# Three early weight gathers issued later in the queue, and a routing mask computed in pieces over two tiles

## The chip, the cores and the metric

One Trainium2 chip, all 8 cores; each core runs the same program on its own 2048 tokens. The metric is the device time of the slowest core in microseconds, the median over runs.

## What is computed

```python
# attention: linear attention with a per-head gate, 16 heads of 64
q = feature_map(x @ Wq.T * SCALE); k = feature_map(x @ Wk.T)     # elu + 1
gate = sigmoid(x @ Wg.T + bg)
S = g_t * S + k_t (outer) v_t;  y_t = q_t @ S                     # scan over tokens
x = layernorm(x + y @ Wo.T)
# feed-forward: a shared expert and the best 2 of 8 experts of each token
probs = sigmoid(x @ Wr.T + rb)
scores, idx = top_k(probs, 2)
cw = sum of one_hot(idx) * scores
out = expert(x, shared) + sum over e of cw[e] * expert(x, e)      # silu(x Wg.T) * (x Wu.T) @ Wd.T
x = layernorm(x + out)
```

The model width is 1024, the width of an expert 2048; x has 16384 tokens. Weights come as float32 and are cast to bfloat16 on their way into SBUF.

## The kernel before

A core goes through four stages.

**Look-back and attention.** After a pass over the tokens of the core before (for the initial state) come 16 tiles of 128 tokens, `for i in range(NT)`, with `g, j = i // 4, i % 4`. TensorE projects k, q and v, transposes, multiplies (scores, L690 and L692), updates the state (`state`), and projects the tile before (`oproj`). VectorE applies the feature map and the gates, copies the transposed k (`kt`, L1235), masks the scores (L1242), adds the residual of the tile before and takes its statistics (`residual`), updates the state (`state_update`) and normalises (`apply_ln`, L1125) the tile two back, which TensorE then transposes (`x1_transpose`, L599). All engines run orders written out by hand and meet by semaphores.

**Routing.** For each group of four tiles the router's logits stand in `lgw`; `route_mask(g)` finds the best two experts of each token by 14 small dependent operations of VectorE and writes `msk`; `ranks(g)` multiplies `msk` by a triangle and by ones on TensorE (L612, L613); `route_rank(g)` copies the two products and `route_run(g)` adds the running counts by eight small dependent operations. For the first three groups all of this happens in tile 4 (g + 1) + 2, that is, tiles 6, 10 and 14; for the fourth in the shared expert's stage.

**Shared expert, first half of the tokens.** 16 steps `it`, then the down products. Tables for the blocks are computed beside it (`tables`).

**Expert blocks.** The tokens of each expert are cut into 23 blocks, `for b in range(NBLK)`: in each group of three a big one (256 tokens), a small one (128) and a big one, and two big ones at the end. The weights of one expert are six "pairs" of 2 MB in bfloat16 (4 MB in float32). Pairs 0 to 3 hold gate and up weights, 4 and 5 the down weights. A block's gate/up part takes pairs 0 to 3 in order, 4 steps of `it` on each (`gate_up`, L736), and its down part pairs 4 and 5 (`down_part`, L747).

POOL issues the pairs as indirect DMAs (`gather_pair(b, s)`, L430), all in one queue of its DMA, with the gathers of the blocks' x rows (`gather_x`, L421) between. If block b has the expert of the block before, its indices lie out of bounds and nothing is moved, but the gather is issued and its semaphore counted all the same. Pairs 3 to 5 have one buffer each. Pairs 0 to 2 have two (`ring` and `spare`), which change with each group of three blocks; so these pairs of the next group's first block can be gathered ahead. `AHEAD` says where: `(b % 3, s): [(nb, ns)]` puts the gather of pair ns of block b + nb behind the gather of pair s of block b. Where b + nb is past the last block, a pair of the shared expert is loaded instead. Each gather first waits until its buffer was last read (`pair_free`): for pairs 0 to 3 the end of the fourth step on it in the block that used the buffer last, for pair 4 and 5 the end of the down part on it.

**Shared expert, second half, and the final sum**, with the rows of both experts of a token gathered from HBM, the normalisation and the stores.

Of the kernel before, what the change touches and what calls it, by code (L numbers as in the profile page):

```python
# [41 lines left out]
SLOT = [0] + [_g % 2 for _g in GRP] + [0]  # L42
NSP = 3
HST = 256
AHEAD = {(1, 1): [(2, 0)], (1, 2): [(2, 1)], (2, 1): [(1, 2)]}
XCOL = []
for _kind, _j in ORDER:
    XCOL.append(_j * (BIG // 128) if _kind == "b" else NBIG * (BIG // 128) + _j * (SMALL // 128))
# [25 lines left out]
def build_program():  # L74
# [36 lines left out]
    def cfs(name):  # L111
        a, n = CF_AT[name]
        return cf[:, a:a + n]
# [116 lines left out]
    with stack:  # L230
# [268 lines left out]
        def _(te):  # L499
# [94 lines left out]
            def x1_transpose(i):  # L594
                te.wait_ge(s_x1, i + 1)
                if i > 0:
                    te.wait_ge(s_x1tf, 2 * i)
                for k in range(8):
                    mm = te.transpose(bank(6 + k // 4, (k % 4) * 128, (k % 4 + 1) * 128),  # L599
                                      xfs(i)[:, k * 128:(k + 1) * 128], idf)  # L600
                mm.then_inc(s_x1t, 1)
# [8 lines left out]
            def ranks(g):  # L610
                te.wait_ge(s_mask, g + 1)
                te.matmul(bank(5, 192, 224), strib, msk[:], start=True, stop=True)  # L612
                te.matmul(bank(5, 224, 256), onesb, msk[:], start=True, stop=True).then_inc(s_rkmm, 1)  # L613
# [17 lines left out]
            for i in range(NT):  # L631
                g, j = i // 4, i % 4
# [42 lines left out]
                if j == 1 and g < 3:  # L675
                    te.wait_ge(s_xb[g + 1], 16)
                    gates(xbsrc(g + 1), s_mg_mm)
                if j == 2 and g >= 1:
                    ranks(g - 1)
                te.wait_ge(s_kte, i + 1)  # L680
                te.wait_ge(s_qte, i + 1)
                if i >= 2:
# [15 lines left out]
                te.wait_ge(s_vev, 2 * i + 2)  # L698
                if j == 1 and g < 3:
                    te.wait_ge(s_gz, 4 + g + 2)  # L700
                if j == 2 and g >= 1:
                    te.wait_ge(s_rkrd, g)
                state(khat[:], vtok, 5, s_smm)
                te.wait_ge(s_sb, i + 1)
                te.wait_ge(s_ae, 4 * i + 2)
# [82 lines left out]
            for it in range(16):  # L788
                if it == 0:
                    te.wait_ge(s_xbt, 8)  # L790
                gate_up(0, it, 2 * it, 512, shrhs(0), 2)
                if it == 1:
                    x1_transpose(15)
                if it == 2:
                    te.wait_ge(s_lg, 15)
                    logits(15)
                if it == 4:
                    te.wait_ge(s_lg, 16)
                    ranks(3)
            te.wait_ge(s_rkrd, 4)  # L800
            te.wait_ge(s_oh, 1)
# [215 lines left out]
        def _(ve):  # L1017
            nv = 0

            def local(inst):  # L1020
                nonlocal nv
                inst.then_inc(s_vl, 1)
                nv += 1

            def settle():
                ve.wait_ge(s_vl, nv)
# [133 lines left out]
            def route_mask(g):  # L1160
                ve.wait_ge(s_re, g + 1)
                s, a, o = rt[:, 0:32], rt[:, 32:64], rt[:, 64:68]
                p1, p2 = oh1[:, 32 * g:32 * g + 32], oh2[:, 32 * g:32 * g + 32]
                local(ve.tensor_scalar(a, rex[:], 1.0, None, ALU.add))
                settle()
                local(ve.reciprocal(s, a))
                settle()
                for k, ph in ((0, p1), (1, p2)):
                    cc = c12[:, 16 * k + 4 * g:16 * k + 4 * g + 4]
                    local(ve.reduce_max(cc, v3(s, 4), axis=AXX))  # L1170
                    settle()
                    local(ve.tensor_tensor(v3(a, 4), v3(s, 4), per_head(cc, 8), ALU.is_equal))
                    settle()
                    local(ve.tensor_tensor(a, a, cfs("pref"), ALU.mult))
                    settle()
                    local(ve.reduce_max(o, v3(a, 4), axis=AXX))
                    settle()
                    local(ve.tensor_tensor(v3(ph, 4), v3(a, 4), per_head(o, 8), ALU.is_equal))
                    settle()
                    if k == 0:  # L1180
                        local(ve.scalar_tensor_tensor(s, ph, -2.0, s, ALU.mult, ALU.add))
                        settle()
                ve.tensor_tensor(msk[:], p1, p2, ALU.add).then_inc(s_mask, 1)

            def route_rank(g):
# [16 lines left out]
            def state_update(i):  # L1202
                ve.wait_ge(s_smm, i + 1)
                ve.wait_ge(s_sb, i + 1)
                if i == NT - 1:
# [7 lines left out]
                ve.tensor_tensor(v3(sst[:], 8), v3(stm[:], 8), per_head(gf[:, 8 * (i + 1):8 * (i + 1) + 8], 64),  # L1213
                                 ALU.mult).then_inc(s_s, 1)

            for i in range(NT):
                g, j = i // 4, i % 4
                o = (g % 2) * 64 + j * 16
                if i >= 2:
                    apply_ln(i - 2)  # L1220
                ve.wait_ge(s_gek, g + 1)
                for h in range(2):
                    ve.wait_ge(s_kr, 2 * i + h + 1)
                    phi_gate(khat, h, gek[:, o:o + 16], s_khat)
                if i >= 2:
                    xbt_copy(i - 2)
                for h in range(2):
                    ve.wait_ge(s_qr, 2 * i + h + 1)
                    phi_gate(qhat, h, geq[:, o:o + 16], s_qhat)
                if j == 2 and g < 3:  # L1230
                    main_d(g + 1)
                if i >= 2:
                    add_rb(i - 2)
                ve.wait_ge(s_ktmm, i + 1)
                ve.tensor_copy(kt, bankb(3)).then_inc(s_kte, 1)  # L1235
                if j == 2 and g >= 1:
                    route_mask(g - 1)
                if j == 1 and g < 3:
                    gate_abs(s_mg_mm, g + 2)
                for a in range(4):  # L1240
                    ve.wait_ge(s_amm, 4 * i + a + 1)
                    ve.scalar_tensor_tensor(  # L1242
                        v3(at[:, a * 512:(a + 1) * 512], 4), v3(bank((3, 4, 6, 7)[a]), 4), HUGE,
                        maskb.rearrange("p (one t) -> p one t", one=1).broadcast_to([128, 4, 128]),
                        ALU.min, ALU.mult).then_inc(s_ae, 1)
                if j == 2 and g >= 1:
                    route_rank(g - 1)
                if i > 0:
                    residual(i - 1)
                if j == 2 and g >= 1:  # L1250
                    route_run(g - 1)
                state_update(i)
                if j == 1 and g < 3:
                    main_l(ve, g + 1)
# [183 lines left out]
            for it in range(16):  # L1438
                for half in range(2):
                    up_mul(2 * it + half, 512, hbuf[:, it * 1024 + half * 512:it * 1024 + (half + 1) * 512])  # L1440
                    if it > 4 and half == 0:
                        next(tab, None)
                if it == 1:
                    xbt_copy(15)
                if it == 2:
                    add_rb(15)
                if it == 3:
                    route_mask(3)
                if it == 4:
                    route_rank(3)  # L1450
                    route_run(3)
                if it > 4:
                    next(tab, None)
# [184 lines left out]
```

## Time and profile before

| | |
|---|---|
| median of 3 runs | 1797.2 us (1796.62, 1797.2, 1805.1) |
| profiled execution, its own time | 1804.15 us |
| its span on the slowest core (core 5) | 1802.6 us |
| spans of cores 0 to 7 | 1748.5, 1780.0, 1765.7, 1796.3, 1775.5, 1802.6, 1755.1, 1787.8 us |
| mean granted clock of TensorE, cores 0 to 7 | 0.984, 0.977, 0.982, 0.973, 0.975, 0.971, 0.980, 0.968 |
| TensorE matmul busy, core 5 | 1650.2 us, 92% |
| VectorE, ScalarE, POOL busy, core 5 | 666.9, 421.0, 249.3 us |
| attention tiles, core 5 | until about 519.7 us |
| expert blocks, core 5 | 693.1 to 1611.9 us |

All times of rows are microseconds from the start of the core's span, if not marked ns. A block of the profile names the line, the engine, the operation and the tiles, output first. A value in square brackets is the idle time of the engine ahead of the instruction and what ended it.

### The profile page before, as it was taken

What the parts mean: (1) busy time and instruction counts of PE and PEld (TensorE: products, weight loads), DVE (VectorE), ACT (ScalarE), POOL (GpSimd) and SP (SyncE); (2) the same over time, 40 slices, a digit from 0 to 9 for tenths busy, and PEclk for the clock granted to TensorE, in tenths of its full rate; (3) what the DMA queues carried; (4) which work ended last, traced back from release to release, by engine and by line L of the source; (5) the groups of instructions that cost most, each with busy time, mean ns of one, the idle gap of its engine ahead of it and who ended that gap; (6) DMA issues with size and microseconds to landing.
All of it is one profiled execution on the core that took longest, in us unless ns stands there. A gap on an engine that the chain in (4) does not pass through costs nothing.

```text
span 1802.6 us, 34860 instructions; the slowest of 8 cores (1748.5 to 1802.6 us)
## 1 busy us (share of the span) xinstructions
PE 1650.2 (92%) x13024; PEld 1059.0 (59%) x13024; DVE 666.9 (37%) x1322; ACT 421.0 (23%) x907; POOL 249.3 (14%) x273
## 2 busy tenths in 40 slices
PE   5999998989889999899797997997979989999896
PEld 2444554545444447677675775776758767764342
DVE  2445767676734412122121211221212112214676
ACT  2233454444422101111111111111111111211100
POOL 2000000000000001212112122121121221103232
PEclk9999999989989999999899999999999989999998
DMA  9955111111196856939769399396792984999974
GB/s 157 183 84 95 60 60 59 60 57 63 48 155 118 137 123 130 186 65 184 138 110 186 75 170 186 74 189 121 120 187 64 176 179 76 184 206 235 301 233 164
DMA packets 61538, 243.33 MB, mean 135 GB/s; under 512 B 17536, under 2 KB 21760, under 8 KB 54976
## 3 DMA queue, kind: packets, MB, share of 16 engines
q0 software_dynamic: 41360, 169.67, 54.6%
q1 hardware_dynamic: 20016, 71.43, 10.9%
q8 instruction: 111, 1.82, 0.4%
q14 instruction: 51, 0.42, 0.1%
HBM read 713.41 MB, written 47.71 MB: 422 GB/s over the span
## 4 chain that ended last, share of the span: by engine, by line
PE 69%; DMA 18%; DVE 6%; issue 4%; ACT 1%; POOL 1%; DVEq 0%; SPq 0%; ACTq 0%; POOLq 0%
PE PS L736 38%; DMA ring<-WALL,idxw 13%; PE PS L747 13%; PE PS L505 10%; PE PS L624 4%; DMA xp<-XPW 2%; DMA OUT<-xf 2%; PE PS L606 1%; PE PS L599 1%; DMA x1tf<-SA 1%; PE PS L775 1%; DVE bst L1154 1%; PE PS L690 0%; DMA xf<-X1F 0%; DVE sst L1213 0%
## 5 line engine op out<-in xcount | busy, mean ns | idle before, releaser
L736 PE MATMUL PS<-xgt,ring 128*128 128x256 bf16 (+1 forms) x3776 | 367.8, 262 | 63.3 <-DMA ring<-WALL,idxw 59.7
L1265 DVE TENSOR_TENSOR hbuf<-sg,PS 128x256 bf16<-128x256 bf16 (+2 forms) x432 | 184.2, 426 | 568.9 <-PE PS L736 555.0
L736 PEld LDWEIGHTS PS<-xgt,ring 128*128 128x128 bf16 x3776 | 332.0, 101 | 96.2 <-issue 64.8
L747 PE MATMUL PS<-ring,hbuf 128*128 128x512 bf16 x1760 | 384.1, 379 | 1.8 <-DVE xf L1474 1.8
L966 ACT ACTIVATE sg<-PS 128x256 bf16<-128x256 f32 (+2 forms) x432 | 167.3, 388 | 642.7 <-PE PS L736 575.1
L747 PEld LDWEIGHTS PS<-ring,hbuf 128*128 128x128 bf16 x1760 | 171.8, 98 | 204.4 <-issue 2.2
L736 PE MATMUL PS<-xb,ring 128*128 128x512 bf16 x1024 | 223.5, 381 | 6.9 <-DVE hbuf L1265 5.8
L736 PE MATMUL PS<-xgt,spare 128*128 128x256 bf16 (+1 forms) x2112 | 203.7, 258 | 6.3 <-DMA spare<-WALL,idxw 6.3
L430 POOL DMA_INDIRECT ring<-WALL,idxw x105 | 104.2, 993 | 749.7 <-PE PS L736 389.3
L736 PEld LDWEIGHTS PS<-xgt,spare 128*128 128x128 bf16 x2112 | 182.6, 98 | 26.4 <-issue 6.7
L736 PEld LDWEIGHTS PS<-xb,ring 128*128 128x128 bf16 x1024 | 100.1, 98 | 129.0 <-issue 10.5
L1502 DVE COPY xf<-PS 128x512 f32<-128x512 f32 x39 | 27.0, 691 | 249.9 <-PE PS L747 249.9
L1012 ACT ACTIVATE xf<-PS 128x512 f32<-128x512 f32 x39 | 23.3, 597 | 264.1 <-PE PS L747 264.1
L414 POOL DMA_DIRECT2D ring<-WSH x12 | 9.3, 780 | 527.6 <-PE PS L505 483.0
L857 ACT ACTIVATE eu<-PS 128x512 bf16<-128x512 f32 x96 | 58.9, 613 | 47.1 <-PE PS L505 47.1
L624 PE MATMUL PS<-wo,v 128*128 128x512 bf16 x256 | 65.4, 414 | 0.0
L505 PE MATMUL PS<-wk,xp 128*128 128x512 bf16 x256 | 59.2, 391 | 6.6 <-DMA wk<-WK 6.5
L505 PE MATMUL PS<-wq,xb 128*128 128x512 bf16 x256 | 60.8, 382 | 0.0
L505 PE MATMUL PS<-wv,xb 128*128 128x512 bf16 x256 | 60.5, 379 | 0.0
L505 PE MATMUL PS<-wk,xb 128*128 128x512 bf16 x256 | 59.7, 387 | 0.0
L858 ACT ACTIVATE eu<-PS 128x512 bf16<-128x512 f32 x96 | 59.1, 616 | 0.0
L505 PE MATMUL PS<-wv,xp 128*128 128x512 bf16 x256 | 57.5, 379 | 0.8 <-DMA wv<-WV 0.8
(215 smaller groups left out, 1202.2 us busy)
## 6 DMA issues: line engine op xcount, KB each, us to landing
ring<-WSH POOLq DMA_DIRECT2D x12, 2048.0 KB, 29.5
YS<-xf SPq DMA_DIRECT2D x39, 512.0 KB, 18.3
xf<-XR SPq DMA_DIRECT2D x16, 512.0 KB, 3.9
X1F<-xf SPq DMA_DIRECT2D x16, 512.0 KB, 2.6
xf<-X1F SPq DMA_DIRECT2D x16, 512.0 KB, 5.8
OUT<-xf SPq DMA_DIRECT2D x16, 512.0 KB, 7.3
xp<-XPW POOLq DMA_DIRECT2D x4, 1024.0 KB, 44.3
xb<-XW POOLq DMA_DIRECT2D x4, 1024.0 KB, 89.0
```

The source lines that it names most:

```text
L430: gp.indirect_dma_start(out=pair_buf(b + 1, s)[:], out_offset=None, in_=WALL[:], in_offset=bass.IndirectOffsetOnAxis(idxw[:, col:col + 1], 0),
L505: mm = te.matmul(out, xsrc(k), slab[:, k * 512:(k + 1) * 512], start=(k == 0), stop=(k == 7))
L599: mm = te.transpose(bank(6 + k // 4, (k % 4) * 128, (k % 4 + 1) * 128), xfs(i)[:, k * 128:(k + 1) * 128], idf)
L624: mm = te.matmul(pbank(i + 1, 6 + h), ytb[:, k * 128:(k + 1) * 128], wo[h][:, k * 512:(k + 1) * 512], start=(k == 0), stop=(k == 7))
L736: mm = te.matmul(bank(2 * up + c % 2, 0, n), pair_buf(seq, q)[:, up * 4096 + k * 512 + ii * 128:up * 4096 + k * 512 + (ii + 1) * 128], rhs ...
L747: mm = te.matmul(bank(4 + 2 * (c % 2) + oh), hbuf[:, ki * hst + c * 128:ki * hst + c * 128 + 128], ring[s][:, w0:w0 + 512], start=(ki == 0 ...
L857: local(sc.activation(e, src, AF.Exp, scale=scale))
L858: sc.activation(r, src, AF.Relu, scale=scale).then_inc(sig, 1)
L966: sc.activation(sg[:, (m % 2) * 512:(m % 2) * 512 + n], bank(m % 2, 0, n), AF.Silu).then_inc(s_sg, 1)
L1012: sc.activation(xfs(u)[:, 0:512], bank(4 + 2 * (c % 2)), AF.Copy).then_inc(s_ya, 1)
L1265: ve.tensor_tensor(hout, sg[:, (m % 2) * 512:(m % 2) * 512 + n], bank(2 + m % 2, 0, n), ALU.mult).then_inc(s_h, 1)
L1502: ve.tensor_copy(xfs(u)[:, 512:1024], bank(5 + 2 * (c % 2))).then_inc(s_yv, 1)
```

## The change

The gathers of the three early pairs move back in POOL's order: pair 0 of block b + 2 from behind pair 1 to behind pair 3 of block b (b % 3 == 1), pair 1 of block b + 2 from behind pair 2 to behind pair 5, and pair 2 of block b + 1 from behind pair 1 to behind pair 3 (b % 3 == 2). For the last blocks the same holds for the first two pairs of the shared expert.

`route_mask` becomes a generator with five stops. In a tile with j == 2 its first three pieces run behind the copy of `kt`, behind the masking of the scores and behind the residual; in the tile with j == 3 the fourth and the fifth piece at the first two of these places, and the last addition behind the residual. Ahead of that addition VectorE waits until the copies of the ranks of the group before are done. `ranks`, `route_rank` and `route_run` of a group move two tiles back, to tiles 8 and 12, and for the third group into step 1 of the shared expert's stage.

```diff
-AHEAD = {(1, 1): [(2, 0)], (1, 2): [(2, 1)], (2, 1): [(1, 2)]}
+AHEAD = {(1, 3): [(2, 0)], (1, 5): [(2, 1)], (2, 3): [(1, 2)]}
...
# TensorE, tile loop
-                if j == 2 and g >= 1:
-                    ranks(g - 1)
+                if j == 0 and g >= 2:
+                    ranks(g - 2)
...
-                if j == 2 and g >= 1:
-                    te.wait_ge(s_rkrd, g)
+                if j == 0 and g >= 2:
+                    te.wait_ge(s_rkrd, g - 1)
...
# TensorE, shared stage
                 if it == 1:
                     x1_transpose(15)
+                    te.wait_ge(s_lg, 15)
+                    ranks(2)
                 if it == 2:
-                    te.wait_ge(s_lg, 15)
+                    te.wait_ge(s_rkrd, 3)
                     logits(15)
                 if it == 4:
                     te.wait_ge(s_lg, 16)
+                    te.wait_ge(s_rkrd, 3)
                     ranks(3)
...
# VectorE, route_mask
                 settle()
                 local(ve.reciprocal(s, a))
                 settle()
+                yield
                 for k, ph in ((0, p1), (1, p2)):
                     cc = c12[:, 16 * k + 4 * g:16 * k + 4 * g + 4]
                     local(ve.reduce_max(cc, v3(s, 4), axis=AXX))
                     settle()
                     local(ve.tensor_tensor(v3(a, 4), v3(s, 4), per_head(cc, 8), ALU.is_equal))
                     settle()
+                    yield
...
                     local(ve.tensor_tensor(v3(ph, 4), v3(a, 4), per_head(o, 8), ALU.is_equal))
                     settle()
+                    yield
...
+                if g > 0:
+                    ve.wait_ge(s_rkrd, g)
                 ve.tensor_tensor(msk[:], p1, p2, ALU.add).then_inc(s_mask, 1)
...
# VectorE, tile loop
+            mask = iter(())
...
                 ve.tensor_copy(kt, bankb(3)).then_inc(s_kte, 1)
                 if j == 2 and g >= 1:
-                    route_mask(g - 1)
+                    mask = route_mask(g - 1)
+                if j >= 2:
+                    next(mask, None)
...
-                if j == 2 and g >= 1:
-                    route_rank(g - 1)
+                if j == 0 and g >= 2:
+                    route_rank(g - 2)
+                if j >= 2:
+                    next(mask, None)
                 if i > 0:
                     residual(i - 1)
-                if j == 2 and g >= 1:
-                    route_run(g - 1)
+                if j == 0 and g >= 2:
+                    route_run(g - 2)
+                if j == 3:
+                    for _ in mask:
+                        pass
+                elif j == 2:
+                    next(mask, None)
                 state_update(i)
...
# VectorE, shared stage
                 if it == 1:
                     xbt_copy(15)
+                    route_rank(2)
+                    route_run(2)
...
                 if it == 3:
-                    route_mask(3)
+                    for _ in route_mask(3):
+                        pass
```

## Rows read from the trace of the kernel before

**Rows 1.** The profile page, its first line.

```profile
span 1802.6 us, 34860 instructions; the slowest of 8 cores (1748.5 to 1802.6 us)
```

**Rows 2.** Waits of TensorE, core 5, expert blocks (total, times, longest us).

```profile
PE PS L736 <- DMA ring<-WALL,idxw: 59.7, 9, 9.8
```

**Rows 3.** The same waits on core 0.

```profile
PE PS L736 <- DMA ring<-WALL,idxw: 9.6, 3, 4.4
```

**Rows 4.** Timeline of TensorE in block 4 (start, us, instructions, idle before).

```profile
850.19 7.31 PE L736 MATMUL PS<-xgt,spare 128*128 128x128 bf16 x128
...
873.02 5.31 PE L736 MATMUL PS<-xgt,ring 128*128 128x128 bf16 x64 [9.68 <-DMA ring<-WALL,idxw]
```

**Rows 5.** The chain that ended last, expert blocks (start us, us, what).

```profile
722.46 30.52 DMA ring<-WALL,idxw
...
758.59 6.91 PE PS L747 x32
...
837.30 35.48 DMA ring<-WALL,idxw
...
914.07 13.81 PE PS L747 x64
927.89 15.72 PE PS L736 x144
944.05 12.24 PE PS L736 x112
...
1315.26 36.32 DMA ring<-WALL,idxw
...
1478.13 6.91 PE PS L747 x32
```

**Rows 6.** DMA view (us to landing), issues at 795.1, 815.9, 824.2, 831.6, 854.9.

```profile
ring<-WALL,idxw POOLq DMA_INDIRECT x1, 17.8
...
spare<-WALL,idxw POOLq DMA_INDIRECT x1, 28.3
...
ring<-WALL,idxw POOLq DMA_INDIRECT x1, 33.3
...
ring<-WALL,idxw POOLq DMA_INDIRECT x1, 41.0
...
spare<-WALL,idxw POOLq DMA_INDIRECT x1, 19.9
```

**Rows 7.** The chain that ended last, attention tiles (output projections).

```profile
269.81 3.57 PE PS L624 x16
...
317.71 3.57 PE PS L624 x16
...
359.26 3.57 PE PS L624 x16
...
409.78 3.57 PE PS L624 x16
...
430.16 3.57 PE PS L624 x16
```

**Rows 8.** Timeline of VectorE in tile 6 (five rows) and in a plain tile (two).

```profile
288.27 0.17 DVE L1164 TENSOR_SCALAR rt<-rex 128x32 f32<-128x32 f32 x1
...
292.23 0.19 DVE L1183 TENSOR_TENSOR msk<-oh,oh 128x32 bf16<-128x32 f32 x1
293.62 2.48 DVE L1242 SCALAR_TENSOR_TENSOR w<-PS,cbt 128x512 bf16<-128x512 f32 x4 [1.20 <-PE PS L692]
...
300.92 0.17 DVE L1197 TENSOR_TENSOR rk<-rk,run 128x8 f32<-128x8 f32 x1
...
303.23 0.69 DVE L1208 TENSOR_TENSOR stm<-sst,PS 128x512 f32<-128x512 f32 x1 [0.24 <-DVE run L1199]
...
337.98 2.48 DVE L1242 SCALAR_TENSOR_TENSOR w<-PS,cbt 128x512 bf16<-128x512 f32 x4 [2.26 <-PE PS L692]
...
341.76 0.69 DVE L1151 TENSOR_TENSOR xf<-xf,PS 128x512 f32<-128x512 f32 x1 [0.70 <-PE PS L624]
```

**Rows 9.** Timeline of TensorE at the end of tile 6.

```profile
307.95 1.06 PE L599 MATMUL PS<-cf,xf 128*128 128x128 f32 x8 [2.57 <-DVE xf L1125]
```

## The prediction

> **What bounds the kernel now.** I read the page first [rows 1], for the span (1802.6 us on core 5, the slowest) and the spread over the cores (down to 1748.5 us, on core 0, which runs the same program on other tokens). Then the waits of TensorE by stage. In the expert blocks core 5 waits 59.7 us in 9 places for a gathered weight pair [rows 2], core 0 only 9.6 us [rows 3]: 50.1 us less waiting beside 54.1 us less span. So a stall of TensorE on weight pairs sets the slowest core.
>
> Where it is, the timeline of TensorE around block 4 tells [rows 4]: block 4 is a small one (b % 3 == 1, matmuls of 128 columns), and it stands 9.68 us ahead of the matmuls of pair 3, in `ring`. The chain [rows 5] shows what came so late: the gather of pair 3, issued at 837.30, lands 35.48 us later. On core 5 this gather moves nothing; blocks 3, 4 and 5 belong to one expert and the indices of block 4 lie out of bounds. It lands late because of what is ahead of it in POOL's DMA queue. The DMA view for single issues [rows 6]: the early pair (6, 0), issued at 824.2, lands after 33.3 us (857.5); the early pair (6, 1), issued at 831.6, after 41.0 us (872.6), and these two are real transfers, 15.1 us apart. The empty gather lands at 872.8, 0.2 us behind. The pattern is there in every group of three blocks: the chain has seven such pieces, 30.52 us in the first group and 34.5 to 36.3 us in the six others.
>
> What a group would last without it, from the chain [rows 5]: small down part 6.91; big gate/up 15.72 + 12.24 and 0.44 for each transposed sub-block (944.05 - 927.89 - 15.72), so 28.84 and 28.40; two big down parts of 13.81; small gate/up 256 matmuls at 7.31 us per 128 [rows 4], 14.62, and 0.9 of transposes. Together 107.3 us. From the small down part at 758.59 to that at 1478.13 are six groups in 719.5 us, 119.9 each. Excess 6 x 107.3 = 643.8, so **75.7 us**. The first group adds about **7.7**: pair 3 is issued at 722.46, some 0.7 us after block 0's gate/up ended; 13.81 + 15.5 us after that end block 1's down part could begin, at 751, not at 758.59. In all 83.4 us, which is more than the waits, as the matmuls after a wait run slow: 64 of them take 5.31 us, not 3.65 [rows 4], after 9.68 us of idling; the granted clock of core 5 is the lower one for more of the time than that of core 0 (0.971 and 0.984 in the mean, 1.2 GHz being the lower of the two levels).
>
> In the attention stage a tile lasts 20.38 us (409.78 to 430.16, [rows 7]); a tile with the mask and its follower last 47.90 (269.81 to 317.71) and 50.52 us (359.26 to 409.78), and the third such pair repeats the first to 0.03. Against 40.76 that is 7.14 + 9.76 + 7.11 = **24.0 us** of excess.
>
> **Part 1, the order of the gathers.** New order in block 4: pairs 0, 1, 2, 3, early (6, 0), 4, 5, early (6, 1); in block 5: 0 to 3, early (6, 2), 4, 5. The wait of each (`pair_free`) is unchanged. Removed: pair 3 no longer stands behind two real transfers. It stands behind pair 5 of block 3 only, needed itself for block 3's down part, and lands with pair 0 of block 4, which was issued at 815.9 and landed 28.3 us later, at 844.2 [rows 6]. TensorE wants pair 3 at about 862 (836.6 + 13.81 + three quarters of 14.6 + 0.9). So the whole stall at pairs 2 and 3 goes: -83.4.
>
> What is late next: the early pair (6, 1). It is issued behind pair 5 of block 4, which waits for block 3's last down matmul (836.6 + 13.81 = 850.4), so near 852.4, 20.8 us later than before. But pair (6, 0), issued at 838.6 and started when the queue is free at 844, is still under way until 857.5. An idle queue shows its start-up in the load issued at 795.1: 17.8 us to landing [rows 6] against some 14.3 for one in a full queue (three of them and some 2 us of empty gathers from 812.9 to 857.5), so 3.5 us; 852.4 + 3.5 = 855.9 is before 857.5 and the transfer loses nothing. It lands at 872.6 as now. Behind it come two gathers of x rows and then pair 0 of block 5, which lands at 854.9 + 19.9 = 874.8 [rows 6], 2.0 us after the 872.8 of pair 3. TensorE without a stall wants it 13.81 + 15.5 + 6.91 = 36.2 after the end of block 3's gate/up, which is 0.7 before the issue of pair 3; so 35.5 us after that issue. The new wait is 35.5 (that landing) + 2.0 - 35.5 = 2.0 us; with the six chain pieces (35.48 here, 36.32 the longest [rows 5]) I get 2.0, 2.0, 2.0, 1.0, 2.8 and 1.1, **+10.9**. The first group gets none (30.52 + 2.0 is under 35.5). After a wait of this size the clock may fall; 64 slow matmuls cost 5.31 - 3.65 = 1.7 above, and I take it for half of six: **+5**, between 0 and 10. If the cover of pair (6, 0) were not there, each early load would end at its own start-up (see rival 1).
>
> Hidden: pair (6, 2) starts when (6, 1) ends, ends near 889, and block 6 begins at 927. The empty gathers of pairs 4 and 5 in block 5 fall behind it and are wanted 28 us after 874. In the last blocks the two moved pairs of the shared expert go out after pairs 3 and 5 of block 22; one load with start-up is 17.8 us and a second behind it 14.3, and ahead of the shared stage lie, for the first, block 21's down part and block 22's 28.4 and 13.8, 56 us, and 42 us for the second. POOL's other work (x rows) keeps its place to 1 us. SP's queue is not touched. The gathers' number is unchanged.
>
> Part 1: -83.4 + 10.9 + 5 = -67.5.
>
> **Part 2, the mask in pieces.** Now: 14 dependent VectorE operations run from 288.27 to 292.42, then the ranks' matmuls, and VectorE idles 1.20 us before the masking [rows 8]. In a plain tile VectorE idles 2.26 us at that place and 0.70 us at the second residual add [rows 8]. Eight operations of the running sums take 2.31 us (300.92 to 303.23) and push TensorE, which then waits 2.57 us for the normalised tile [rows 9]. By pieces, at 0.29 us an operation ((292.23 - 288.27) / 13 is 0.30): pieces 1 (0.7) and 4 (0.9) fall into the 2.26 us idle and cost 0. Pieces 2 (0.6) and 5 (0.9) fall ahead of the residual with 0.70 idle behind: 0 and 0.2. Piece 3 (0.9) and the last addition (0.3) lie on the chain residual, state, normalisation: 1:1. So tiles 6, 10, 14 get 0.95 and 7, 11, 15 get 0.5. The rank copies (0.3) hide in the 0.70 idle, the running sums do not: 2.4 us in tiles 8 and 12. The third group's rank goes into the shared stage (it == 1), 2.6 us of VectorE beside 6.9 us of matmuls per `it`: 0. Sum 3 x 0.95 + 3 x 0.5 + 2 x 2.4 = 9.2, and 1 us for one lowered clock after such a wait. **-24.0 + 10.2 = -13.8.** Bounds: if all 4.2 + 2.6 us of work of each group lay on the path, 3 x 4.2 + 2 x 2.6 = 17.8, so -6; if only the running sums did, -19. I take the middle, nearest to the measured idle times.
>
> **Sum.** 1802.6 - 67.5 - 13.8 = 1721.3 span, with the 1.5 us outside it 1722.8. The profiled execution (1804.15) lies 7 us above the median of the runs. As its extra time may be in the waits that vanish, I put the new median a little below: **1720 us**.
>
> **Rivals.**
> 1. *Late early pairs.* If a load's start-up does not overlap the load ahead, (6, 0) lands at 844.2 + 17.8 = 862.0 and (6, 1) at 879.8, and block 5's wait is 9.2 us and not 2.0: 6 x 7.2 = 43 us more, 1763. If only (6, 1) loses it, 875.3, so 2.7 more in each group, 16 us, 1736. Centre 1750 us. For it: the later issue, with a margin of only 1.6 us (855.9 against 857.5). Against: (6, 0) has 5 us of lead, 838.6 against 844.2.
> 2. *Not the order of the queue.* If the empty gather were late by itself and not by what is ahead, part 1 gives nothing and only part 2 is left: 1804 - 14, scaled to the median 1783 us. Against: it lands 0.2 us behind (6, 1). The Trainium skill (DMA: Bandwidth & Descriptors, section "Two DMAs through the same engine are not ordered") says that descriptors of one queue start in order but that completions are not ordered; by that an empty gather could finish ahead of the load before it. The trace has the two 0.2 us apart and in issue order.
> 3. *Contention, the slower side.* Groups of 109 us put the same six loads into less time on all eight cores. The chain from the issue at 795.1 to the landing at 872.6 holds five loads in 77.5 us, and 28.8 us more until the next group's first; to be 0.5% slower than now a group must last some 123 us, so each load 17.4 us and not 14.3. From there it decides: 1810 us. Against: the pieces of the chain keep to 34.5 to 36.3 us over six groups, while the cores drift apart by up to 54 us. The Trainium skill (HBM Reference, section "Specifications") gives two cores 716 GB/s to share, about 358 each; one load reads 4.19 MB in 14.3 us, 293 GB/s, which is below that share, so by this page the loads would not slow down.
>
> **Chances.** Forecast (1705 to 1735) 0.77; rival 1 (1735 to 1765) 0.13; part 2 gains nothing, part 1 as forecast (near 1734) 0.04; rival 2 0.04; rival 3 0.02. Range: from no new wait at all (1706) to the milder half of rival 1, 1704 to 1748. Within 0.5% (about what a measurement tells apart here) 0.03, slower 0.02, faster 0.95.
>
> **What the new profile would show.** Right: no wait of TensorE at pair 2 or 3 of blocks 1, 4, ..., 19; one of 1 to 3 us at pair 0 of blocks 5, 8, ...; groups of 108 to 110.5 us; TensorE's wait for `msk` gone, and 2.4 us more than usual for the normalised tile only in tiles 9 and 13. Wrong: waits over 4 us at block 5's pair 0 (rival 1), the old wait at pair 3 (rival 2), or loads over 15 us each (rival 3); other cores than 5 with a span above it.

## The result, and the profile after

The changed kernel takes 1764.4 us in the median of 4 runs (1757.6 to 1779.5), the kernel before beside it 1796.9 us. The ratio is 0.985 [0.9803, 0.9896]: 1.5% faster. A repetition gave 0.9784 [0.973, 0.9838]. All medians and ratios here are over the fast executions of a kernel; in the others the cores of one die showed a lower granted clock and they took 2 to 15% longer. The forecast was 1720 us, with a range from 1704 to 1748. The direction came true, between a third and a half of the gain did, and the time lies outside the range.

The profiled execution took 1760.0 us. The first line of its page, its line of busy times, and three lines of its costliest groups (after the bar: busy us and mean ns of one, then the idle time just before the group and what ended most of it):

```profile
span 1758.4 us, 34864 instructions; the slowest of 8 cores (1725.3 to 1758.4 us)
...
PE 1649.9 (94%) x13024; PEld 1058.6 (60%) x13024; DVE 665.2 (38%) x1322; ACT 420.5 (24%) x907; POOL 246.6 (14%) x273
...
L736 PE MATMUL PS<-xgt,ring 128*128 128x256 bf16 (+1 forms) x3776 | 364.9, 260 | 16.8 <-issue 9.5
...
L736 PE MATMUL PS<-xb,ring 128*128 128x512 bf16 x1024 | 225.2, 382 | 10.1 <-DVE hbuf L1283 9.0
L736 PE MATMUL PS<-xgt,spare 128*128 128x256 bf16 (+1 forms) x2112 | 211.1, 263 | 10.9 <-issue 6.9
```

"issue" means that the engine waited for nothing that the profile shows. The spans of the cores:

```profile
core 1: 1758.4 us, clock 0.979
...
core 4: 1725.3 us, clock 0.988
core 5: 1740.8 us, clock 0.983
```

The slowest core is now core 1; core 5 [rows 1], on which the whole sum was made, is 61.8 us faster than it was. The waits of TensorE in the expert blocks, core 5 first (total, times, longest us), which answer to [rows 2]:

```profile
PE PS L736 <- issue: 14.0, 7, 4.1
...
PE PS L736 <- DVE hbuf L1283: 3.4, 2, 1.8
...
PE PS L747 <- issue: 2.2, 1, 2.2
...
PE PS L736 <- DMA spare<-WALL,idxw: 1.6, 1, 1.6
```

Core 1, after:

```profile
PE PS L736 <- issue: 16.4, 12, 2.0
...
PE PS L736 <- DVE hbuf L1283: 8.9, 14, 1.0
```

And core 1 before, which I had not read for the forecast:

```profile
PE PS L736 <- DMA ring<-WALL,idxw: 30.8, 7, 9.1
PE PS L736 <- ACT sg L966: 11.1, 12, 1.6
PE PS L736 <- DVE hbuf L1265: 4.6, 9, 2.0
```

The wait for gathered weights fell from 59.7 us to 1.6 on core 5 and from 30.8 to nothing on core 1. But TensorE still stops inside the small blocks. Block 4 on core 5 after, the stretch of [rows 4] (start, us, instructions, idle before):

```profile
838.76 8.20 PE L736 MATMUL PS<-xgt,spare 128*128 128x128 bf16 x144
846.80 1.06 PE L775 MATMUL PS<-cbt,xg 128*128 128x128 bf16 x16
847.69 2.84 PE L736 MATMUL PS<-xgt,spare 128*128 128x128 bf16 x48
850.37 1.67 PE L736 MATMUL PS<-xgt,ring 128*128 128x128 bf16 x27
853.20 2.23 PE L736 MATMUL PS<-xgt,ring 128*128 128x128 bf16 x37 [1.15 <-issue]
855.26 7.07 PE L747 MATMUL PS<-ring,hbuf 128*128 128x512 bf16 x32
863.96 6.27 PE L736 MATMUL PS<-xgt,spare 128*128 128x256 bf16 x56 [1.63 <-DMA spare<-WALL,idxw]
```

Pair 3 no longer stops anything, the new wait at pair 0 of block 5 is there with 1.63 us (2.0 forecast), and a further stop of 1.15 us stands in the middle of pair 3's matmuls, whose weights had all arrived.

Cut at the ends of the down parts, the times of the cores say where the gain came from (us; a group of three blocks seven times; "small" is the sum over the seven small blocks, each from the end of the down part ahead of it to the end of its own):

| core, kernel | attention ends | 7 groups | of these small | last gate/up | after it | end |
|---|---|---|---|---|---|---|
| 5 before | 519.8 | 834.8 | 240.3 | 118.3 | 72.6 | 1802.6 |
| 5 after | 509.7 | 778.4 | 182.1 | 123.7 | 71.9 | 1740.8 |
| 1 before | 522.1 | 817.8 | 223.2 | 114.9 | 68.1 | 1780.0 |
| 1 after | 507.7 | 799.3 | 204.8 | 123.2 | 71.1 | 1758.4 |

Core 5 gained 56.4 us in the groups, where 67.5 were forecast; core 1 gained 18.5. Core 1's small blocks last 29.3 us in the mean, core 5's 26.0; I had taken 22.4 for one without a stall. The last gate/up part, of the shared expert, costs 5.4 us more on core 5 and 8.3 us more on core 1.

Two kinds of stop fill the small blocks. The first is the one above. Block 19 has the longest of core 5:

```profile
1398.60 0.72 PE L736 MATMUL PS<-xgt,ring 128*128 128x128 bf16 x10
1403.44 6.75 PE L736 MATMUL PS<-xgt,ring 128*128 128x128 bf16 x77 [4.12 <-issue]
```

The DMA queues of core 5 in two stretches around it, 1396 to 1401 us and 1401 to 1402.2 (packets, MB, share of 16 engines):

```profile
q0 software_dynamic: 162, 0.70, 100.4%
q1 hardware_dynamic: 76, 0.25, 12.1%
```

```profile
q0 software_dynamic: 15, 0.25, 128.6%
q8 instruction: 1, 0.02, 4.9%
```

A share near 100% means that the weight gathers (q0) keep all 16 engines full. An instruction packet comes at 1401.1 and is through at 1402.1; 1.4 us later TensorE goes on. Every "issue" stop over 0.9 us in a small block of core 5 ends like this, 0.9 to 1.8 us after a packet of this queue: packets end at 961.1, 1068.7, 1184.6, 1292.9, and TensorE goes on at 962.6, 1069.7, 1186.0, 1294.3. The page counts 111 such packets of 16 KB for TensorE's 26,048 instructions, one for some 235, and a small block, 144 matmuls and as many weight loads in 8.20 us, uses so many in 6.7 us. So my reading became: TensorE ran out of instructions, since their packets waited behind weight packets. The other cores bear out the first half of it. All eight run the same program, and on all of them these stops stand at the same ten places in it (after matmul 235 of block 4, 199 of block 7, 208 of block 16, transposes counted) and behind the same packet of the queue (the 53rd, 61st and 86th). There are 41 of over 0.9 us on the eight cores, the longest 5.6 us (core 7, block 1).

The second kind is on the cores of one die, 0 to 3. Block 4 on core 1:

```profile
845.50 0.97 POOL L421 DMA_INDIRECT xg<-XG,idxx  x1 [0.27 <-issue]
846.27 0.28 ACT L969 ACTIVATE sg<-PS 128x128 bf16<-128x128 f32 x1 [3.65 <-remote]
...
846.70 1.01 PE L736 MATMUL PS<-xgt,spare 128*128 128x128 bf16 x8 [1.62 <-issue]
847.83 0.29 DVE L1283 TENSOR_TENSOR hbuf<-sg,PS 128x128 bf16<-128x128 bf16 x1 [3.51 <-remote]
...
848.63 1.00 POOL L430 DMA_INDIRECT spare<-WALL,idxw  x1 [2.16 <-remote]
```

ScalarE, VectorE and POOL pause together for 2 to 3.7 us ("remote": another core, or something that the profile does not know), just as POOL has issued gathers in a row, and TensorE waits for their products. This recurs at the same place in all seven small blocks of core 1. The "issue" of the row at 846.70 belongs to it too: such a stop of 1.6 us stands after matmul 64 of all seven small blocks of this core, 4 to 18 us after the last instruction packet, 11.4 us in all; only the rest of the "issue" waits of core 1 is of the first kind. Cores 4 to 7 have no such pause.

### The profile page after: what moved, and what is told of

It is laid out like the page before. It is cut to its first block, busy times and chain, and to the rows that moved or that the text cites. A ratio compares the mean times of both kernels' runs of the same rounds, so it can differ in the third digit from the quotient of the medians.

```text
span 1758.4 us, 34864 instructions; the slowest of 8 cores (1725.3 to 1758.4 us)
## 1 busy us (share of the span) xinstructions
PE 1649.9 (94%) x13024; PEld 1058.6 (60%) x13024; DVE 665.2 (38%) x1322; ACT 420.5 (24%) x907; POOL 246.6 (14%) x273
## 4 chain that ended last, share of the span: by engine, by line
PE 80%; DVE 6%; DMA 6%; issue 4%; another core or an unknown queue 1%; ACT 1%; POOL 0%; DVEq 0%; ACTq 0%; POOLq 0%; SPq 0%
PE PS L736 41%; PE PS L747 22%; PE PS L505 10%; DMA xp<-XPW 2%; PE PS L624 2%; DMA ya<-YS,idxy 1%; PE PS L606 1%; PE PS L775 1%; PE PS L599 1%; DMA OUT<-xf 1%; DVE w L1253 1%; DMA YS<-xf 1%; DVE bst L1157 1%; DMA xf<-X1F 1%
## 5 line engine op out<-in xcount | busy, mean ns | idle before, releaser
L736 PEld LDWEIGHTS PS<-xgt,ring 128*128 128x128 bf16 x3776 | 327.8, 100 | 50.9 <-issue 19.7
L736 PE MATMUL PS<-xb,ring 128*128 128x512 bf16 x1024 | 225.2, 382 | 10.1 <-DVE hbuf L1283 9.0
L736 PE MATMUL PS<-xgt,spare 128*128 128x256 bf16 (+1 forms) x2112 | 211.1, 263 | 10.9 <-issue 6.9
L736 PEld LDWEIGHTS PS<-xgt,spare 128*128 128x128 bf16 x2112 | 188.5, 101 | 32.3 <-issue 12.7
L624 PE MATMUL PS<-wo,v 128*128 128x512 bf16 x256 | 60.2, 390 | 0.0
```

The costliest lines, as they stand in the source:

```text
L624: mm = te.matmul(pbank(i + 1, 6 + h), ytb[:, k * 128:(k + 1) * 128], wo[h][:, k * 512:(k + 1) * 512], start=(k == 0), stop=(k == 7))
L736: mm = te.matmul(bank(2 * up + c % 2, 0, n), pair_buf(seq, q)[:, up * 4096 + k * 512 + ii * 128:up * 4096 + k * 512 + (ii + 1) * 128], rhs ...
```

## Experiments

Each ratio is to the kernel before on the same chip in the same session, with its 95% interval.

**The changed kernel again.** No edit.

> The changed kernel as it is, on the chip of the three runs beside it. Both theories: ratio to the kernel before 0.980 to 0.990; the median of the cores' shared second stage (block 22's last down matmul to the last down stage's begin) 118 to 124 us.

1764.9 us, ratio 0.9784 [0.973, 0.9838]; cores from 1736.1 to 1762.6 us. The result stands; what two sessions differ by is some 0.7%.

**Each part by itself.** The kernel before with the new order of the gathers only:

```
-AHEAD = {(1, 1): [(2, 0)], (1, 2): [(2, 1)], (2, 1): [(1, 2)]}
+AHEAD = {(1, 3): [(2, 0)], (1, 5): [(2, 1)], (2, 3): [(1, 2)]}
```

> The kernel before with the new order of gathers alone; the mask is made at once, in tiles 6, 10 and 14. Theory A (the stalls on pairs go, and what appears in their place is short stops of the small blocks and a later final stage): attention stage as before (about 519 to 522 us to its end), no wait for pair 3 in the small blocks, span 10 to 14 us above the changed kernel: 1765 to 1775 us, ratio 0.985 to 0.995. Rival B (the order of gathers gains nothing, all of the gain is the mask): 1797 us, ratio 1.00.

1779.5 us, ratio 0.9875 [0.9803, 0.9947]. The attention stage ends at 520 to 524 us as before, the groups take 776 to 802 us, the last gate/up 122 to 128 us. So the late stage's loss comes with the order of the gathers alone.

The changed kernel with the old order (the same line reversed):

> The changed kernel with the old order of gathers. Theory A: attention stage ends 10 to 14 us earlier than before, the waits for pair 3 are all there, 1783 to 1788 us, ratio 0.992 to 0.995. Rival B: as the changed kernel, ratio 0.98 to 0.99. Rival C (an earlier start of the experts is eaten by the transfers): ratio 1.00.

1787.8 us, ratio 0.9921 [0.9881, 0.9961]. The attention stage ends at 508 to 511 us, 8 to 14 us earlier, the last gate/up takes 112 to 117 us, and the small blocks last up to 38 us. The two parts add: 1.25% and 0.8%, and 2.2% together in the same session.

**The shared expert's two early pairs where they were.** Block 22 keeps the old positions:

```
+LAST = {(1, 1): [(2, 0)], (1, 2): [(2, 1)]}
...
-for nb, ns in AHEAD.get((b % 3, s), ()):
+for nb, ns in (LAST if b == NBLK - 1 else AHEAD).get((b % 3, s), ()):
```

> The changed kernel, but in the last block the first two pairs of the shared expert go out where they did before the change (behind pairs 1 and 2 of block 22). Theory A: the final stage's gate and up part is 114 to 118 us as before the change and not 118 to 124, the wait of TensorE for VectorE in it loses 4 to 5 us, and the kernel is 4 to 8 us faster than the changed one. Rival (the final stage is slower because the cores now arrive in it together): no difference, within 2 us.

1766.6 us, ratio 0.9814 [0.9747, 0.9882]. The last gate/up takes 117 to 128 us, no less than in the changed kernel. The idea that these two pairs cause the loss in the last stage fell. (The kernels below that move early pairs or x rows keep block 22 like this as well.)

**No weight traffic.** This kernel leaves out the transfer of all expert weights after block 0: all their indices are out of bounds, and each gather is issued but moves nothing.

```
+local(ve.memset(wix[:, NPAIR:NBLK * NPAIR], FAR))
+settle()
```

> The changed kernel with all gathers of expert weights after block 0 out of bounds: the gathers are issued and counted, but nothing is moved, so every block computes with the first expert's weights (left out: the weight traffic of seven experts and six pairs of the shared one's second half stay as they are). Theory A (the short stops in the small blocks come from weight transfers, which hold up the fetch of instructions and of semaphore updates): every small block lasts 22.3 to 22.8 us on every core, TensorE's waits put down to issue are under 3 us in the expert blocks, seven groups last 749 to 753 us. Rival D (the stops belong to the small matmuls' handshakes with ScalarE and VectorE): small blocks keep 24 to 29 us. For the final stage: if its waits come from all cores arriving in it together, its gate and up part stays at 118 to 127 us.

A single execution, 1751.7 us. Its slowest core is only 8 us below the changed kernel's, but the two dies come apart (two lines of the view of the cores, then the waits of TensorE on core 1 in the expert blocks; core 5 has none at all there):

```profile
core 1: 1750.1 us, clock 0.981
...
core 5: 1708.5 us, clock 0.990
```

```profile
PE PS L736 <- ACT sg L969: 12.6, 7, 2.5
PE PS L736 <- DVE hbuf L1283: 8.4, 11, 1.6
PE PS L736 <- issue: 2.4, 3, 1.6
```

On cores 4 to 7 all but one of the small blocks last 22.1 to 22.4 us and the seven groups 749 to 750; block 4 of core 5 shows what one without a stop looks like:

```profile
830.11 8.20 PE L736 MATMUL PS<-xgt,spare 128*128 128x128 bf16 x144
838.14 1.06 PE L775 MATMUL PS<-cbt,xg 128*128 128x128 bf16 x16
839.04 2.84 PE L736 MATMUL PS<-xgt,spare 128*128 128x128 bf16 x48
841.72 3.74 PE L736 MATMUL PS<-xgt,ring 128*128 128x128 bf16 x64
845.29 7.07 PE L747 MATMUL PS<-ring,hbuf 128*128 128x512 bf16 x32
852.20 13.05 PE L736 MATMUL PS<-xgt,spare 128*128 128x256 bf16 x118
```

On cores 0 to 3 they last 25 to 29 us even so. Both accounts are therefore half true: the stops behind an instruction packet need the weight traffic (none over 0.9 us is left on any core), and the common pause does not. The 2.4 us of "issue" above belong to the pause. The last gate/up still takes 122 to 129 us, so its loss does not come from the experts' weight transfers either.

**No loads beside the small block.** The changed kernel with all three early pairs behind pair 5 of the big block that ends a group (b % 3 == 2), and none inside a small block:

```
-AHEAD = {(1, 3): [(2, 0)], (1, 5): [(2, 1)], (2, 3): [(1, 2)]}
+AHEAD = {(2, 5): [(1, 0), (1, 1), (1, 2)]}
```

> All three early pairs behind the last pair of the block with b % 3 == 2, so that no weights move while the next small block or the end of its predecessor runs, and six loads follow one another in the two big blocks. Theory A: small blocks 22.3 to 23.5 us on all cores from the second group on, no wait at pair 0 of block 5; in exchange pair 5 of the next block is late by 0 to 4 us in each group; groups 108 to 111 us, kernel 0 to 15 us faster than the changed one, ratio to the kernel before 0.97 to 0.98. Rival D: small blocks as in the changed kernel (23 to 29 us), kernel as the changed one or up to 15 us slower.

The profiled execution took 1818.2 us, its cores 1783 to 1817 (the changed kernel: 1725 to 1758). Small blocks last 22.1 us on cores 4 to 7 and 24 to 27 on the others, as after leaving the traffic out. But now the late pairs of the block behind are late for its down part; TensorE's waits on core 5:

```profile
PE PS L748 <- DMA ring<-WALL,idxw: 51.8, 14, 5.8
PE PS L737 <- issue: 0.8, 1, 0.8
```

No stop behind an instruction packet is left on any core here either, with all the weights moving. So the mechanism held and my expected gain did not: the loads need the small block's time, and what can be chosen is where in it they stand.

**A gap between the two loads.** The second early pair goes out in block 5 (behind its pair 1) instead of block 4 (against the kernel of the shared pairs above; the line that reads `LAST` is left out here and below):

```
-AHEAD = {(1, 3): [(2, 0)], (1, 5): [(2, 1)], (2, 3): [(1, 2)]}
+AHEAD = {(1, 3): [(2, 0)], (2, 1): [(1, 1)], (2, 3): [(1, 2)]}
```

> As e3, but the second early pair one place later (behind pair 1 of the block with b % 3 == 2, so behind the empty pairs 0 and 1 of that block). Theory A: the wait of 1 to 2 us at pair 0 of blocks 5, 8, ... goes, the stops in the small blocks stay; kernel 3 to 8 us faster than e3. Rival: the wait moves to pair 2 of the same block or another stop takes its place: within 3 us of e3.

1744.6 us, ratio 0.9665 [0.956, 0.977]; the seven groups take 754 to 762 us on cores 4 to 7. Both accounts had expected the stops in the small blocks to stay; most went. Repeated on another chip:

> The kernel with the second early pair one place later, once more, beside the two below: 1740 to 1752 us, ratio 0.965 to 0.975; small blocks 22.1 to 23.5 us on cores 4 to 7 and 24 to 28 us on cores 0 to 3.

1740.2 us, ratio 0.9722 [0.9685, 0.9759]. Here the pause was on the other die, cores 4 to 7: their small blocks last 24 to 28 us save the first, and those of cores 0 to 3 22.1 to 22.6 us save the first and the last (groups 752 to 756 us). Core 1 in block 4:

```profile
835.83 6.58 PE L737 MATMUL PS<-xgt,spare 128*128 128x128 bf16 x115
842.25 1.06 PE L776 MATMUL PS<-cbt,xg 128*128 128x128 bf16 x16
843.14 2.84 PE L737 MATMUL PS<-xgt,spare 128*128 128x128 bf16 x48
845.82 3.74 PE L737 MATMUL PS<-xgt,ring 128*128 128x128 bf16 x64
849.39 7.07 PE L748 MATMUL PS<-ring,hbuf 128*128 128x512 bf16 x32
856.30 15.88 PE L737 MATMUL PS<-xgt,spare 128*128 128x256 bf16 x144
```

All weights move here, and the stops put down to "issue" are gone from this block. Between the last large packet (16 KB) of the first early pair and the first of the second there are 5 to 13 us in these two runs and at most 2.2 us in the changed kernel. Stops over 0.9 us behind an instruction packet, on all eight cores: 15 and 13 here, 10 and 11 of them in block 1, against 41 and 44 in the two profiles of the changed kernel. So two loads close behind one another bring them, and behind block 1 a load by itself hardly does.

**The first early pair later as well,** behind pair 4 instead of pair 3:

```
-AHEAD = {(1, 3): [(2, 0)], (2, 1): [(1, 1)], (2, 3): [(1, 2)]}
+AHEAD = {(1, 4): [(2, 0)], (2, 1): [(1, 1)], (2, 3): [(1, 2)]}
```

> As e6, with the first early pair behind pair 4 and not pair 3, 7 us later, so that the DMA queue runs empty once more before it. Theory A (TensorE's next 16 KB of instructions comes through only when the weight transfers leave a gap): the first group's small block falls from 25 to 32 us towards 23 and the others stay at 22 to 23 on cores 4 to 7; 2 to 6 us faster than e6. Rival (the gap ahead of the second pair was enough, and the queue's end now comes later): pair 2 of blocks 5, 8, ... waits, same as e6 or up to 10 us slower.

1745.0 us, ratio 0.975 [0.972, 0.978]: no better than the kernel with the gap. The first small block, which I hoped to shorten, lasts 28.7 to 35.4 us. The second early pair's large packets now follow mostly 1 to 4 us behind the first's, and the stops are back: 33 on the eight cores against 13. A pause of the queue ahead of the first load does not help; one between the two does.

**The x rows later.** On top of the kernel with the gap, the gathers of x rows for the next block go out behind pair 2 in every third block, which splits POOL's four gathers in a row:

```
-if b + 1 < NBLK:
+if b + 1 < NBLK and b % 3 != 2:
     gather_x(b + 1)
 for s in range(0 if b % 3 else NSP, NPAIR):
     gather_pair(b, s)
+    if s == 2 and b % 3 == 2:
+        gather_x(b + 1)
```

> As e6, with the two gathers of x rows of block 6, 9, ... behind pair 2 of block 5, 8, ... and not ahead of its pair 0, so that POOL issues two DMAs in a row at the small block's begin and not four. Theory E (on cores 0 to 3 ScalarE, VectorE and POOL stop together for 3 to 4 us in each small block because so many small transfers end there at once): small blocks on cores 0 to 3 fall from 24 to 28 us to 22 to 24 us, kernel 8 to 20 us faster than e6. Rival (what stops these cores is something else than POOL's burst): no change there, within 4 us of e6.

1728.7 us in the median of four executions (1724.3 to 1746.6), ratio 0.968 [0.9623, 0.9737]. On the die with the pause most small blocks last 23.6 to 24 us, not 25.3. TensorE's waits on core 5, first with the gap alone, then with the x rows later:

```profile
PE PS L737 <- ACT sg L970: 13.6, 12, 1.6
...
PE PS L737 <- DVE hbuf L1284: 3.0, 8, 0.5
```

```profile
PE PS L739 <- ACT sg L972: 4.7, 7, 0.8
PE PS L739 <- DVE hbuf L1286: 2.3, 6, 0.4
```

The waits behind the pause shrink from 16.6 to 7.0 us, and do not go. The pause moved with the gathers of x rows. With the gap alone ScalarE stands for 3.4 to 4.0 us (ended by "remote") some 5 us into most small blocks of cores 4, 5 and 7; now it does not, and stands instead until some 18 us into the block, for 1.0 to 1.4 us and twice for 3.4 to 3.5, again on the cores of this die alone. In the one kernel and in the other it ends 2 to 3 us after POOL has issued these gathers (core 5, block 13). So these gathers have part in it; why only one die pauses is open.

**The last stage.** There TensorE waits for VectorE's products (after first, then before; core 5, last gate/up):

```profile
PE PS L736 <- DVE hbuf L1283: 9.5, 5, 5.5
```

```profile
PE PS L736 <- DVE hbuf L1265: 5.8, 3, 3.8
```

VectorE stands in front of a gathered row of `ya`. If the final sum's steps begin later, this should go:

```
-                if m >= 6:
+                if m >= 10:
```

> The changed kernel with VectorE's final sums beginning four halves later in the last gate and up part (m >= 10 and not m >= 6). Theory A (the final stage is longer because VectorE stands at a gathered row of YS that lands late, with the products for TensorE queued behind it): the gate and up part falls from 118 to 126 to 112 to 117 us; the tail behind it grows by 3 to 8 us. Rival (the contention slows something else): the part stays above 118 us.

1764.0 us, ratio 0.9772 [0.9689, 0.9856]. The last gate/up falls to 111 to 115 us, with 0.2 us of that wait left on core 5, but what follows takes 79 to 82 us and not 71: the same work is only moved. This shows the place of the loss, not its origin.

## Why the forecast was wrong

Against its own span, the forecast was 1721.3 us for core 5. Core 5 needed 1740.8, and core 1, now the slowest, 17.6 more. By steps:

1. **"So the whole stall at pairs 2 and 3 goes: -83.4." This step failed.** The waits for weights did go: in the expert blocks no core has one longer than 2.6 us. But the term was sized against a small block that lasts 22.4 us once its weights are there, and the new small blocks last 22 to 33 us. The 22 us are right for an undisturbed one (22.1 without the weight traffic, and with the gap). What I took for a floor of the kernel was not its floor beside two loads back to back: there TensorE runs out of instructions. A part of this had been hidden. In the kernel before, on core 5, the packet that the same matmul needs came inside the wait for pair 3 in blocks 1, 10 and 13, but ahead of it in the other four; in block 4 it was through at 860.3, and the 9.68 us wait [rows 4] began at 863.3. There the packet itself comes later now, 12.8 us into the block and not 9.9. In the open the eight cores had 21 such stops before and have 41 after. (The 7.7 us for the first group are 7.5 by the prediction's own figures, which changes nothing.)
2. **That core 5's sum gives the time. Failed too,** and the prediction had named this sign of being wrong, "other cores than 5 with a span above it". Only its wait for weights made core 5 the slowest. The cores of one die carried another cost in their small blocks, the common pause. The 15.7 us of waits for ScalarE and VectorE on core 1 stood in the trace of before, and I read only cores 5 and 0. A removed wait is worth, to the end, the slowest core's time before minus that of the core which is slowest afterwards. Core 1 had only 30.8 us of waits for weights to lose and gained 18.5 in the groups.
3. The new wait at block 5 (+10.9 in all) was over-sized: 1.63 us in block 4's group on core 5 against 2.0, and no other wait for weights in that core's expert blocks. In the other groups the small block is late itself, which hides it. The landing came as worked out: TensorE's wait for pair 0 ended at 864.0, where the prediction's steps, counted from the end of block 3's gate/up at 825.1, give 863.3. Its clock term did not show there, as the granted clock behind the 1.63 us wait is 1.00; behind the 4.12 us stop of block 19 it is 0.64. With these two terms at 15.9, core 5's groups should have gained 67.5 and gained 56.4: 11.1 us of the miss.
4. Part 2 (-13.8) was right within its bounds of -6 to -19: core 5 reached the end of the attention stage 10.1 us earlier, core 1 14.4, and by itself it gave 8 to 14 us. TensorE's wait for `msk`, 8.9 us in three places on core 5, is gone, and its waits for the normalised tile rose from 10.3 to 15.0 us.
5. Costing the order at nothing in the last stages ("56 us" of cover) failed, though not for the cover, since the shared expert's pairs were in time: the last gate/up was 5.4 us longer on core 5 and 8.3 on core 1. With the 11.1 us of step 3, which are the stops of step 1, and the 3.7 us that step 4 fell short this closes core 5's account: 11.1 + 3.7 + 5.4 - 0.7 (the part after it) = 19.5 us over the forecast.

The rivals missed it as well. Late early pairs (the first) would show waits for `spare` over 4 us; the longest on any core is 1.7. The queue was the cause (against the second), and the third, slower loads, would have shown in the same waits. To the rule that the second rival takes from the Trainium skill: after the change, too, the empty gathers keep the order. On core 5 the last large packet of a real load ended at 828.2, and the empty gathers issued behind it at 811.5 and 818.9 landed at 830.3 and 830.5.

What held the instruction packets is bounded from two sides: no weight traffic, or 5 to 13 us between the large packets of the two loads, and all or nearly all the stops are gone; two loads with at most 2.2 us between them, and they are there. The Trainium skill (DMA: Bandwidth & Descriptors, section "Queues, rings and completion order") says that each DMA engine takes the queues in turn, packet by packet; a packet of that section is some 9 to 17 descriptors, and whether a packet in the rows is one, no run here shows. If it is, an instruction packet should wait for one weight packet, which takes 1.2 to 2.2 us here (nine in ten of them on core 5), and the shorter stops agree with that; those of 2.3 to 5.6 us are longer.

Two things stay open. The loss in the last stage comes with the new order, is not from the shared pairs' place, and not from expert weight traffic. In the kernels with the old order the cores of one die reach that stage spread over 31 to 45 us, in those with the new one over 2 to 20; that they then want the same memory at once would fit, but no run set the cores apart by itself, and with the gap the cores that came 20 us apart still took 117 to 123 us. And nothing here says why the gathers pause the engines of one die and not of the other.

The best kernels were those with the gap: 3.4% and 2.8% below the kernel before in two sessions, against 1.5% and 2.2% for the changed one in two others. With the x rows later it is 3.2%, which this spread does not tell from the gap alone.

## What to carry to other kernels

Before pricing a wait at its full length, ask what else happens inside it: instruction packets, other engines' pauses and clock losses are free there and come into the open afterwards, so the price needs an undisturbed sample of the same stretch on the same core. Make the sum for the second and third slowest cores too, with their other waits; the gain ends at the first core that has less to lose. And when loads are moved in a queue beside dense short matmuls, leave a gap between them rather than set them back to back (5 us and more helped here, 1 to 2 us did not), and look for stops at the same instruction on every core.

## What the runs showed of the hardware

- TensorE stops for 1 to 5.6 us with all data there, at the same matmuls on every core, and starts 0.9 to 2.4 us after a 16 KB instruction packet was carried (eight cores, the changed kernel), beside two weight loads back to back, in short matmuls that use one packet in 6.7 us. Without loads beside the short matmuls this does not occur in any small block, and with 5 to 13 us between the loads it is rare behind the first group (5 and 2 stops on eight cores, against 29 and 33).
- ScalarE, VectorE and POOL of core 1 pause together for 2 to 3.7 us, once in each small block, and ScalarE twice for 5.5 us without weight traffic; the other cores of this die have the pause in many small blocks, those of the other die in none. It is the die of cores 0 to 3 in the first sessions and of cores 4 to 7 in the last, which was on another chip; it moved when the gathers of x rows moved. Without weight loads a small block lasts 25.0 to 28.8 us on that die and 22.1 to 23.0 on the other.
- Gathers whose indices are all out of bounds landed 2.1 to 2.5 us after their issue in 72 of 83 cases on core 5 of the kernel without weight traffic, in the others after 2.8 to 4.3 us and once 10.6, so empty ones are nearly free by themselves.
